# Cross attention: the order of the context product, the query product and the scores on TensorE

**Trace summary.** One profiled execution on the slowest core, in us unless ns is written; L12 is line 12 of the kernel. 1 busy time (PEld: TensorE's weight loads), 2 busy tenths in 40 slices (PEclk: granted clock), 3 DMA queues, 4 the chain that ended last, 5 costly groups with the idle time before them and its releaser, 6 DMA issues.

```text
span 368.3 us, 5331 instructions; the slowest of 8 cores (364.4 to 368.3 us)
## 1 busy us (share of the span) xinstructions
PE 356.2 (97%) x1926; PEld 283.4 (77%) x1926; DVE 258.8 (70%) x457; ACT 169.9 (46%) x317; POOL 133.6 (36%) x149
## 2 busy tenths in 40 slices
PE   8799999999999999999899999999999999999994
PEld 8588888988988887775665676458888888887983
DVE  1685755574584749888999478646799987768754
ACT  3588324353233611476556424727064754656410
POOL 4247641200010008255997746415715200000170
PEclk9999999999999999999999999999999999999999
DMA  7970031420504552044442331051200000000013
GB/s 194 319 218 0 4 142 44 124 62 2 184 3 130 162 144 65 14 100 120 121 115 61 99 104 31 1 174 57 71 0 0 3 0 3 0 0 0 6 40 116
DMA packets 12860, 27.91 MB, mean 76 GB/s; under 512 B 2273, under 2 KB 4450, under 8 KB 11682
## 3 DMA queue, kind: packets, MB, share of 16 engines
q1 hardware_dynamic: 12754, 27.17, 25.5%
q0 software_dynamic: 80, 0.39, 0.4%
HBM read 19.04 MB, written 2.10 MB: 57 GB/s over the span
## 4 chain that ended last, share of the span: by engine, by line
PE 76%; DVE 11%; DMA 5%; POOL 3%; issue 2%; SPq 1%; ACT 1%; POOLq 0%; DVEq 0%; ACTq 0%
PE psum L367 45%; PE psum L603 12%; PE psum L496 4%; DVE cmx L1338 4%; PE psum L527 3%; PE psum L546 3%; PE psum L568 2%; DMA f_v<-in_s_wqk 2%; PE psum L375 2%; PE psum L556 2%; POOL xs L891 2%; DMA wv<-p 1%; DMA f_expert<-in_expert_rows,row 1%; DVE zt L1257 1%; DVE stats L1235 1%
## 5 line engine op out<-in xcount | busy, mean ns | idle before, releaser
L1338 DVE TENSOR_REDUCE cmx<-psum 128x2 f32<-128x512 f32 x64 | 42.3, 681 | 11.8 <-PE psum L527 11.4
L1083 ACT ACTIVATE f_v<-psum 128x512 f32<-128x512 f32 x64 | 34.7, 596 | 22.9 <-PE psum L546 22.9
L1391 DVE SCALAR_TENSOR_TENSOR f_zt<-psum,smalls,f_v 128x512 f32<-128x512 f32 x64 | 43.3, 742 | 0.0
L864 POOL TENSOR_SCALAR rstd<-mv 128x1 f32<-128x1 f32 x24 | 5.9, 246 | 101.4 <-DVE mv L1237 100.8
L899 POOL TENSOR_TENSOR f_pt<-f_v 128x512 f32<-128x512 f32 x24 | 31.3, 1313 | 18.5 <-PE psum L556 10.1
L1108 ACT ACTIVATE f_zt<-f_zt 128x1024 f32<-128x1024 f32 x32 | 33.5, 1052 | 1.3 <-DVE f_zt L1391 1.3
L527 PEld LDWEIGHTS psum<-keys,wv 97*128 97x128 f32 x128 | 21.9, 189 | 15.4 <-issue 8.3
L1101 ACT ACTIVATE f_p<-psum,smalls 128x512 f32<-128x512 f32 x16 | 11.0, 688 | 49.1 <-PE psum L367 49.1
L367 PE MATMUL psum<-zt,q 128*128 128x256 f32 (+3 forms) x192 | 33.5, 329 | 0.0
L367 PEld LDWEIGHTS psum<-zt,q 128*128 128x128 f32 x192 | 29.4, 189 | 2.6
L527 PE MATMUL psum<-keys,wv 97*128 97x256 f32 x128 | 27.3, 299 | 2.5 <-DVE cmx L1338 1.4
(11 more groups left out here) (155 smaller groups left out, 707.5 us busy)
## 6 DMA issues: line engine op xcount, KB each, us to landing
f_cwq<-in_classes SPq DMA_DIRECT2D x4, 1024.0 KB, 7.1
xs<-in_x SPq DMA_DIRECT2D x8, 256.0 KB, 10.1
wv<-p SPq DMA_DIRECT2D x16, 128.0 KB, 2.5
wv<-inv SPq DMA_DIRECT2D x16, 128.0 KB, 2.5
f_v<-in_s_wqk SPq DMA_DIRECT2D x3, 512.0 KB, 8.3
f_wv<-in_s_wvT SPq DMA_DIRECT2D x1, 1024.0 KB, 13.2
cross_keys<-inv SPq DMA_DIRECT2D x4, 256.0 KB, 6.8
keys<-cross_keys SPq DMA_DIRECT2D x4, 256.0 KB, 3.4
```

Of the source, the lines that this page charges most:

```text
L1083: nc.scalar.activation(cpT[:, n % 2, j, c, :], stps[:, c, :], ACT.Exp, scale=cross_scale).then_inc(cp_done, 1)
L1338: nc.vector.tensor_reduce(cmx[:, k // 2 % 4, at:at + 2], sps[:, s, :].rearrange("p (a n) -> p a n", a=2), AX.X, ALU.max).then_inc(cmax_don ...
L1391: nc.vector.scalar_tensor_tensor(diff[:, u % 2, c, :], units.filled(dve, "rec", u, c), b2[:, e, c:c + 1], zf[:, blk, c, :], ALU.add, ALU.s ...
```

**Starting point.**

- median of three runs: 370.12 us
- time of the profiled execution: 370.13 us
- its span, the slowest of 8 cores: 368.3 us
- all cores' spans: 364.4 to 368.3 us
- TensorE busy: 356.2 us, 97%
- VectorE busy: 258.8 us, 70%
- ScalarE busy: 169.9 us, 46%
- GpSimd busy: 133.6 us, 36%
- granted TensorE clock: 0.997 to 1.000

**Computes.**

```python
# cross attention, 16 heads of 32, STRIDE = 4
q = (query @ Wq + bq)   # split in heads, the same for k and v of the context
scores = einsum('bhtd,bhsd->bhts', q, k) * HEAD_DIM ** -0.5
scores = where((s_idx - h_idx) % 4 != 0, -inf, scores)   # a head sees every fourth key
attn = softmax(where(key_padding_mask, -inf, scores))
context = einsum('bhts,bhsd->bhtd', attn, v)
x = x + context @ Wo + bo
```

**Modification.** In the groups whose last step computed a whole query product (steps 7, 11, 15 and 19), the product is now parted: two of its four chunks run at the end of the step before, a third in the last step, then the first half of the scores by query that the next step would have begun with, then the fourth chunk. The next step holds only the second half of these scores, placed ahead of its scores by key. In the same groups the context product of the group before runs in the group's second step, straight behind the sums, and no longer in the third. The other engines' queues are left as they are.

```diff
+        PARTED_QUERIES = {k: n for k, n in QUERY_STEPS.items() if n > 3}
+        TIMES_V_STEPS = {n * GH + (1 if n * GH + GH - 1 in PARTED_QUERIES else 2): n - 1 for n in range(1, NG)}
...
                     k = n * GH + j
-                    if k + AHEAD < NH:
+                    if k - 1 in PARTED_QUERIES:
+                        cross_scores(k + AHEAD, (1,))
+                    elif k + AHEAD < NH:
                         cross_scores(k + AHEAD, (0,))
                     scores_by_key(n, j)
-                    if k + AHEAD < NH:
+                    if k + AHEAD < NH and k - 1 not in PARTED_QUERIES:
                         cross_scores(k + AHEAD, (1,))
                     if k in MAX_STEPS:
                         max_rows(MAX_STEPS[k])
                     if j == 1 and n >= 1:
                         sums(n - 1)
-                    if j == 2 and n >= 1:
-                        cross_times_v(n - 1)
+                    if k in TIMES_V_STEPS:
+                        cross_times_v(TIMES_V_STEPS[k])
...
                     if k in FIRST_QUERIES:
                         queries(3, FIRST_QUERIES[k])
-                    elif k in QUERY_STEPS:
-                        queries(QUERY_STEPS[k])
+                    elif k + 1 in PARTED_QUERIES:
+                        queries(PARTED_QUERIES[k + 1], range(0, 2))
+                    elif k in PARTED_QUERIES:
+                        queries(PARTED_QUERIES[k], range(2, KC - 1))
+                        cross_scores(k + 1 + AHEAD, (0,))
+                        queries(PARTED_QUERIES[k], range(KC - 1, KC))
```

**Estimate beforehand.** TensorE, busy 97% of the span, was taken to bound the kernel. Recovered waits of 0.2 + 0.6 + 0.1 + 0.2, about 1.1 us, led to a forecast of 369.2 us, range 367.6 to 370.6.

**Outcome.** New time over old: 1.0248, so slower.

The changed kernel takes 378.37 us (378.32 to 380.19, three runs) against 370.12 us: slower, by a ratio of 1.0248 with a 95% interval of 1.0215 to 1.0282. The profiled execution took 378.32 us. Code lines have moved: L527 of before is L529 now, L546 is L548, L1257 (VectorE's remainder of a row block of the output weights) is L1265, L887 and L899 (GpSimd's bias adds and probability adds) are L895 and L907. A remainder is what is left of a number once its rounded part is taken off; VectorE computes it with a subtraction. Executions slowed on a whole die at a lower clock, as two of the kernel before with its adds late were, are left out of the ratios; the long cores here are another matter, as the clock of the slowest is at 1.00 in every stretch from 0 to 180 and from 200 to 340 us.

What follows compares the result with a forecast made beforehand.

Steps and rivals of the forecast that it cites:

- Nothing but TensorE's waits can come back, 2.2 us in all.: In the four groups with a query product, TensorE's waits of 0.17, 0.99, 0.89 and 0.17 us: ceiling, 0.6% of 370.
- Half of the next scores ahead of the query product's last chunk: VectorE gets one maximum inside its 1.40 us hole; TensorE's first wait (0.17 us) goes, the second falls 0.99 to perhaps 0.4.
- The context product straight behind the sums costs 0: A 2.9 us stretch without new scores, which VectorE fills with the query remainder and a backlog of maxima; priced at 0.
- In the third group VectorE is busy 14.46 of 15 us and has no hole to fill.: Of TensorE's 0.89 us wait there, only what was gained before is taken back, a term of 0.1 us.
- The strongest way to the other side: Half scores wait for late stacked queries, 0.5 us in two groups, and VectorE starves in the context stretch: 371.3 us.

**Why the prediction was wrong.**

**The main cause of the measured 8.25 us is a collision of VectorE with GpSimd, which the new order of TensorE's queue brings about.** One VectorE subtraction with both inputs in SBUF (the remainder of a row block of the output weights, 0.68 us alone) met a run of back-to-back GpSimd adds and was held until the run ended: 4.73 to 4.76 us on five of eight cores. TensorE waited 5.0 us for the maxima behind it, where it waited 1.33 us on a core that was not hit, and then ran at the 1.2 GHz level (granted clock 0.50), worth another 2.4 us on the slowest core and 1.6 to 3.1 us on the others that were hit. On the slowest core the longer wait (3.7 us) and the clock (2.4 us) come to 6.1 of the 8.25 us. The metric is the slowest core, so one core that is hit sets it. With GpSimd's four bias adds moved out of that stretch, and nothing else altered in the changed kernel, no core of the traced execution was hit and the time was 371.09 us, a ratio of 1.006 (1.0041 to 1.008) to the kernel before in place of 1.0248.

The Trainium skill, "SBUF — State Buffer", section "SBUF: two separate sides", says that a VectorE instruction with two SBUF inputs contends with a GpSimd instruction that reads SBUF, that whichever starts first has the shared ports for its whole instruction, and that the other fully blocks. The trace agrees on the three cores that were not hit (1.07 to 1.08 us, a turn at the running add's end). On the others it goes further: three adds that GpSimd began later than VectorE's operation went ahead of it. On the clock, "TensorE: Matmul & The Clock Gate", section "What's actually happening", of the Trainium skill says that the throttled state is the default and that activity releases the throttle. The trace agrees: on the slowest core the clock fell to 0.50 within the 5.0 us in which TensorE idled, and was back at 1.00 after TensorE had worked again.

**The second cause is the order itself, about 2 us on every core.** With the adds moved away, 371.09 us against 369.01 for the kernel before on that chip is left. The prediction priced running the context product straight behind the sums at 0, since VectorE would have the query remainder and a backlog of maxima to go on with. It had not: VectorE stood idle for 1.78 us there. That is the same kind of hole as the 1.40 us behind the whole query product before, moved to the front of the step in which VectorE has the most to do (maxima, normalisation, remainder), so TensorE then waited 1.33 and 1.01 us at steps 13 and 17 on core 0, where before it waited 0.17 and 0.28 us; with the adds moved away the two waits are still 0.94 and 1.04 us there. The parting of the query product does it too: with the context product left in the third step and the query product parted, the hole was 1.35 us and TensorE's waits 1.18 and 1.06 us, and two executions without a held core took 371.33 and 371.56 us against 369.01 (two more, which by their spans had held cores, took 375.36 and 376.51 us). The two costs do not add, as both delay the same VectorE queue. The whole query product had been cover: its 2.75 us ran while VectorE worked off the last step, and the change put half of it where VectorE was idle.

Step by step:

- *Nothing but TensorE's waits can come back, 2.2 us in all.* Sound as a ceiling on the gain, but on one core: 1.88 of the 2.2 us are two waits of the slowest core, of 0.99 and 0.89 us, and on the other seven cores the four waits sum to 0.8 to 1.1 us. Above all, the sum was made from waits that were let shrink and never grow: one grew to 5.0 us, and on the cores that were not hit two grew to 1.3 and 1.0 us. (A gain of 1.1 us off 370.12 gives 369.0 us, where 369.2 was forecast; nothing hangs on that.)
- *Half of the next scores ahead of the query product's last chunk gives VectorE one maximum inside its hole, and 0.65 us of its chain moves forward.* VectorE got the maximum, but it paid nothing: with only this of the change, and GpSimd's bias adds moved away, the kernel took 370.73 us, 1.002 (0.9998 to 1.0041) of the kernel before, whose adds were in place. The wait on VectorE became one of 0.41 us on ScalarE, whose exponentials then gate the scores by key. And the prediction passed over the first half of the query product going into the step before, which costs (above).
- *The context product straight behind the sums costs 0, as VectorE has other work.* Wrong: VectorE idled 1.78 us there, and about 2 us of the time come of it and of the parting. With it early and nothing else changed, the kernel took 376.22 us (1.0203), with the held operation on some cores in it too.
- *In the third group VectorE is busy 14.46 of 15 us and has no hole to fill.* The row was read as fixed work. Part of it was waiting for GpSimd: remainders of 1.54 to 1.77 us stood beside one of 0.68 us, and the same row had GpSimd at 15.00 of 15. A busy time that depends on a neighbour was taken as a constant. This is the step that missed the 6 us. The four remainders on the slowest core before:

```profile
174.87 0.68 DVE L1257 TENSOR_TENSOR zt<-f_zt,zt 128x512 fp32r<-128x512 f32 x1
...
180.70 1.54 DVE L1257 TENSOR_TENSOR zt<-f_zt,zt 128x512 fp32r<-128x512 f32 x1
...
185.90 1.77 DVE L1257 TENSOR_TENSOR zt<-f_zt,zt 128x512 fp32r<-128x512 f32 x1
...
192.64 1.71 DVE L1257 TENSOR_TENSOR zt<-f_zt,zt 128x512 fp32r<-128x512 f32 x1
```

- *The strongest way to the other side: the half of the scores waits for its stacking transfer in two groups and VectorE starves in the context stretch, 371.3 us.* The transfer was wrong: none of TensorE's waits of a microsecond or more in the changed kernel's loop is a transfer's. The starved VectorE came as named, and the forecast itself had it at 0. Together they were priced at 1.2 us, a ratio of 1.003; the order without the collision measured 1.006, and the collision was in no term.

Open: why, from the same moment of the same add, some cores are held and some not. In the changed kernel all eight started 0.75 to 0.77 us into an add and five were held; with the start at 0.67 to 0.69 us six were; in the kernel before, starts at 0.07 to 0.36 us and at 0.94 to 1.00 us were never held in its trace. All held operations of the traces began in one of GpSimd's bias adds, 0.67 to 0.78 us into it; those that began 0.83 to 0.85 us into a bias add, with further adds close behind it, were never held (18 operations, 0.98 to 0.99 us). Starts at 0.73 to 0.75 us into a probability add, the other kind, were not held either: on no core of the kernel before with the bias adds moved away, of the same with half of the scores inside the query product, or of the kernel with only the parted query product, where the bias adds were in place. So the moment seems to count, and the kind of add or the run behind it may; no run here separates them.

**What to carry to other kernels.**

Before reordering one engine's queue, list the VectorE operations with two SBUF inputs that overlap back-to-back GpSimd work: a subtraction that takes 1.5 us beside one that takes 0.68 us is a sign that its duration belongs in part to the neighbour, and a new order elsewhere that shifts when it starts can turn it into 4.7 us. Ask of each matmul block what it covers: a long product directly behind scores lets VectorE catch up, and moved to where VectorE is idle it costs what it seemed to save. On several cores look at every core's span and not only the slowest's; two classes of cores under one program point to a race for something shared.

**What the runs showed of the hardware.**

- A VectorE operation that is ready can be passed over by several later GpSimd operations. It was held for 4.73 to 4.83 us, through three further adds of 1.25 to 1.29 us, and ended 0.54 to 0.56 us after the last of them, in all fourteen cases of three traces. Where it got its turn instead, in eighteen cases of four traces, the next add took 1.71 to 1.73 us.
- The outcome differs between cores at equal timing to 0.02 us: 4.73 us at 0.76 us into an add on core 3, 1.08 us at 0.77 us on core 0.
- After 5.0 us of idle TensorE inside a stretch that is otherwise busy, TensorE worked for some 5 us at a granted clock of 0.50 on core 4 of the changed kernel: 3.7 us more wait, 2.4 us more in the clock. On the five cores with the same stall the clock cost 1.6 to 3.1 us.
